# Products for the attention maximum: 128 rows of contraction, or two chunks on 64 rows each

### What does this kernel compute?

```python
x = x + _L0_xcond_ref(_layernorm(x), ctx_2048, ctx_2048, itok)     # x, ctx: (4, 512, 512)
# in it, for each sample b and head h (q, k, v: 64 x 512):
s = SCALE * jnp.log(k_length)
attn = jnp.einsum('bhdq,bhdk->bhqk', qh, kh)                       # contraction over d = 64
attn = jax.nn.softmax(s * attn, axis=-1)
out = jnp.einsum('bhqk,bhdk->bhdq', attn, vh)
x = x + _L0_ffn_ref(_layernorm(x), gate_w, w1, w2, w3, sw1, sw2, sw3)
```

### Which lines change?

The query's low part moves to rows 64 to 127 of `q_lo`, and the rounded keys of `k_h1` to the same rows; the row of the maximum and the row of ones move to row 0, and rows 1 to 63 are zero. The products for the maximum take 64 rows: chunk 0 (and 2) multiplies `q_hi` rows 0 to 63 by `k_hl` rows 0 to 63 (rounded k), chunk 1 (and 3) multiplies `q_hi` rows 64 to 127 by `k_h1` rows 64 to 127 (rounded k again). Before, one product over 128 rows contracted rounded q with rounded k and with the low part of k. The low scores contract 128 rows where they contracted 96.

```diff
-    q_f = sb("q_f", [DH, L])
+    q_f = sb("q_f", [P, L])
@@ gpsimd, queries
-            nc.gpsimd.tensor_scalar(q_f[:, :], xd[p][0:DH, :], rstd[p][0:DH, 0:1], rstd[p][0:DH, 1:2], ALU.mult,
+            nc.gpsimd.tensor_scalar(q_f[DH:P, :], xd[p][DH:P, :], rstd[p][DH:P, 0:1], rstd[p][DH:P, 1:2], ALU.mult,
                                     ALU.add).then_inc(qf_made, 1)
-            nc.gpsimd.tensor_tensor(q_lo[p][0:DH, :], q_f[:, :], q_hi[p][0:DH, :].bitcast(F32),
+            nc.gpsimd.tensor_tensor(q_lo[p][DH:P, :], q_f[DH:P, :], q_hi[p][DH:P, :].bitcast(F32),
                                     ALU.subtract).then_inc(qlo_made, 1)
@@ scalar, highs and max_row
-            nc.scalar.activation(k_h1[p][0:DH, :], kd[p][0:DH, :], ACT.Copy).then_inc(kh1_made, 1)
+            nc.scalar.activation(k_h1[p][DH:P, :], kd[p][DH:P, :], ACT.Copy).then_inc(kh1_made, 1)
-            nc.scalar.activation(q_lo[p][DH:DH + 1, :], ps_max[0:1, 0, :], ACT.Copy).then_inc(row_made, 1)
+            nc.scalar.activation(q_lo[p][0:1, :], ps_max[0:1, 0, :], ACT.Copy).then_inc(row_made, 1)
@@ tensor, max_scores
-            pe.wait_ge(klo_made, 2 * i + p + 1)
+            pe.wait_ge(khi_made, 2 * i + p + 1)
+            pe.wait_ge(kh1_made, 2 * i + p + 1)
             pe.wait_ge(qhi_made, 2 * i + p + 1)
...
-            for j in range(2):
-                last = nc.tensor.matmul(ps_max[:, j, :], q_hi[p][:, bass.ts(2 * half + j, P)], k_hl[p][:, :],
-                                        start=True, stop=True)
+            for j, k_high in enumerate((k_hl[p], k_h1[p])):
+                last = nc.tensor.matmul(ps_max[:, j, :], q_hi[p][head_rows[j], bass.ts(2 * half + j, P)],
+                                        k_high[head_rows[j], :], start=True, stop=True)
@@ tensor, scores_high
+            pe.wait_ge(klo_made, 2 * i + p + 1)
@@ tensor, scores_low
-                last = nc.tensor.matmul(ps_s[:, c, :], chunk_keys(k_h1[p], c, 96), q_lo[p][0:96, :],
+                last = nc.tensor.matmul(ps_s[:, c, :], chunk_keys(k_h1[p], c, P), q_lo[p][:, :],
                                         start=False, stop=True)
```

More of the change, by code:

```diff
@@ L493, in _ @@
         for p in range(2):
-            nc.vector.tensor_copy(q_lo[p][DH:96, :], zeros_f[DH:96, :])
-            nc.vector.tensor_copy(k_h1[p][DH:96, :], zeros_f[DH:96, :]).then_inc(consts_made, 1)
+            nc.vector.tensor_copy(q_lo[p][0:DH, :], zeros_f[0:DH, :])
+            nc.vector.tensor_copy(k_h1[p][0:DH, :], zeros_f[0:DH, :]).then_inc(consts_made, 1)
         dve.wait_ge(consts_made, 4)
         for p in range(2):
-            nc.vector.tensor_scalar(k_h1[p][DH:DH + 1, :], zeros_f[DH:DH + 1, :], 1.0, None,
+            nc.vector.tensor_scalar(k_h1[p][0:1, :], zeros_f[0:1, :], 1.0, None,
                                     ALU.add).then_inc(consts_made, 1)
```

### What did one profiled run look like?

One profiled execution on the slowest core, in us unless ns is written; L12 is line 12 of the kernel. 1 busy time (PEld: TensorE's weight loads), 2 busy tenths in 40 slices (PEclk: granted clock), 3 DMA queues, 4 the chain that ended last, 5 costly groups with the idle time before them and its releaser, 6 DMA issues.

```text
span 696.8 us, 13079 instructions
## 1 busy us (share of the span) xinstructions
PE 643.6 (92%) x3644; PEld 521.5 (75%) x3644; DVE 577.0 (83%) x933; ACT 396.3 (57%) x568; POOL 341.7 (49%) x434
## 2 busy tenths in 40 slices
PE   3799999999999988999979999999999999999881
PEld 2465656566666625999969999999999999999870
DVE  5478899999999876887588989989989889895793
ACT  4677788788887763112246566566565565664100
POOL 5467778787887540063213543442434435312534
PEclk9899999999999998999999999999999999999996
DMA  6463444443434520303669999999999999972776
GB/s 208 124 205 106 128 132 127 127 129 118 154 108 140 192 84 8 125 1 91 215 178 303 296 290 294 300 293 296 276 314 282 292 303 302 283 230 88 250 239 250
DMA packets 90846, 137.34 MB, mean 197 GB/s; under 512 B 11096, under 2 KB 51032, under 8 KB 90816
## 3 DMA queue, kind: packets, MB, share of 16 engines
q1 hardware_dynamic: 83456, 112.84, 52.4%
q0 software_dynamic: 7360, 24.12, 10.3%
HBM read 99.70 MB, written 20.97 MB: 173 GB/s over the span
## 4 chain that ended last, share of the span: by engine, by line
PE 50%; DVE 5%; DMA 3%; issue 2%; POOL 1%; SPq 1%; ACT 0%; POOLq 0%; DVEq 0%; ACTq 0%
PE ps_h L1404 11%; PE ps_h L1405 11%; PE ps_h L1406 10%; PE ps_y L1421 6%; PE ps_y L1422 6%; PE ps_y L1423 5%; DVE x L1324 1%; DMA w_f<-in_L_ffn_w_dram 1%; PE ps_y L1431 1%; DMA xt<-ys 1%; DMA x_rows<-xn,slots_in 1%; SPq L45 1%; DVE x_lo L1147 1%; POOL x_rows L1003 0%; DVE g_f L1160 0%
## 5 line engine op out<-in xcount | busy, mean ns | idle before, releaser
L1404 PE MATMUL ps_h<-x_hi,w_hi 128*128 128x256 f32 x744 | 210.5, 283 | 6.8 <-DVE x_lo L1147 6.7
L1405 PE MATMUL ps_h<-x_lo,w_hi 128*128 128x256 f32 x744 | 209.9, 282 | 0.0
L1406 PE MATMUL ps_h<-x_hi,w_lo 128*128 128x256 f32 x744 | 209.0, 281 | 0.0
L1404 PEld LDWEIGHTS ps_h<-x_hi,w_hi 128*128 128x128 f32 x744 | 134.3, 181 | 8.9 <-DVE x_lo L1147 7.5
L1405 PEld LDWEIGHTS ps_h<-x_lo,w_hi 128*128 128x128 f32 x744 | 134.0, 180 | 1.2
L1406 PEld LDWEIGHTS ps_h<-x_hi,w_lo 128*128 128x128 f32 x744 | 134.8, 181 | 0.0
L683 PE MATMUL ps_o<-probs,v_t 128*128 128x512 f32 x256 | 119.8, 592 | 0.0
L1013 POOL DMA_INDIRECT ys<-y_sb,slots_out x46 | 50.6, 1100 | 99.6 <-ACT y_sb L1089 85.5
L524 DVE TENSOR_REDUCE qmax<-ps_max 128x2 fp32r<-128x1024 f32 x64 | 78.3, 1224 | 16.0 <-PE ps_max L639 13.7
L86 DVE TENSOR_TENSOR w_lo<-w_f,w_hi 128x1408 fp32r<-128x1408 f32 x50 | 79.0, 1618 | 7.2 <-ACT w_hi L75 6.4
L1078 ACT ACTIVATE silu<-ps_h 128x256 f32<-128x256 f32 (+1 forms) x93 | 33.9, 373 | 78.0 <-PE ps_h L1406 77.3
(11 more groups left out here) (148 smaller groups left out, 1180.0 us busy)
## 6 DMA issues: line engine op xcount, KB each, us to landing
w_f<-in_L_ffn_w_dram SPq DMA_DIRECT2D x46, 704.0 KB
w_f<-in_L_ffn_w_dram SPq DMA_DIRECT2D x23, 512.0 KB, 4.7
xt<-x_rows SPq DMA_DIRECT2D x184, 64.0 KB, 5.8
xd<-in_x_dram SPq DMA_DIRECT2D x64, 128.0 KB, 2.6
kd<-in_ctx_dram SPq DMA_DIRECT2D x64, 128.0 KB, 2.6
xt<-ys SPq DMA_DIRECT2D x12, 512.0 KB, 5.3
w_f<-in_L_ffn_w_dram SPq DMA_DIRECT2D x23, 192.0 KB, 5.7
k_rows<-in_ctx_dram SPq DMA_DIRECT2D x64, 64.0 KB, 2.0
```

Of the source, the lines that this page charges most:

```text
L1404: nc.tensor.matmul(acc, hi[:, c, cols], x_hi[b][:, c, :], start=c == 0, stop=False)
L1405: nc.tensor.matmul(acc, hi[:, c, cols], x_lo[b][:, c, :], start=False, stop=False)
L1406: last = nc.tensor.matmul(acc, lo[:, c, cols], x_hi[b][:, c, :], start=False, stop=c == KC - 1)
```

### What were the times without the change?

| | before |
|---|---|
| median of 3 runs | 698.32 us |
| profiled execution, its own time | 698.72 us |
| its span | 696.8 us |
| PE matmul busy | 643.6 us (92%) |
| DVE busy | 577.0 us (83%) |
| ACT busy | 396.3 us (57%) |
| POOL busy | 341.7 us (49%) |
| PE busy in 100 to 180 us | 77.78 of 80 us |
| DVE busy in 100 to 180 us | 73.98 of 80 us |
| ACT busy in 100 to 180 us | 65.67 of 80 us |
| POOL busy in 100 to 180 us | 63.47 of 80 us |
| L639 (maximum's products) | 128 matmuls, 52.0 us busy, mean 488 ns |

### Faster or slower?

New time over old: 1.0032, so close to no change.

The changed kernel took 699.55 us, the median of 20 runs, and the kernel before 696.95 us, the median of 20 runs beside it: a ratio of 1.0032, with a 95% interval of 1.0019 to 1.0044. That ratio is about 2.2 us (the medians themselves lie 2.6 us apart), small but clear of the noise. A gain of 1 us, to 697.3 us, had been forecast.

The account below looks back on a forecast made before the run. It took GpSimd, gapless over 14.24 us for two heads, to set the pace. Faster maxima could take at most its 10.7 us of waits for VectorE; it counted 1 us gained: 697.3 us, range 692.5 to 701.0.

Parts of the forecast that it names:

- TensorE doesn't set the pace in the steady state: Attention stage: GpSimd goes through two heads' 14.24 us without waiting for another engine, so TensorE's saving wouldn't move the end.
- a pair costs TensorE 0.27 us instead of 0.54: Attention's 64 maximum pairs: if the row halves overlap, each costs 0.27 us instead of 0.54, TensorE giving up 17 us.
- The way to slower that was named: Attention: switching between 128-row and 64-row products stops TensorE, 0.27 us more a pair, 709 us; slower by over 0.5%: 0.12.
- 6 us of slack: TensorE's slack before the maximum, about 0.38 us in every second step, to be taken off the 17 us of stops.
- GpSimd's list keeps its length on the upper rows: Attention stage: GpSimd's two query operations move to the upper partitions at the same size, 64x512, adding nothing to its list.

### Why the forecast failed

**That TensorE doesn't set the pace in the steady state: right for the kernel before, and only for it.** GpSimd's gapless 14.24 us for two heads did hide TensorE, whose own list was 6.64 us a head. With GpSimd's subtraction for the low part of k cut from 512 to 64 columns, the kernel before became 0.9% faster, and the price of the change rose from 0.3% to 1.2%. By this a longer list of TensorE could show; that a shorter one would not have shown was never run.

**That a pair costs TensorE 0.27 us instead of 0.54, 17 us less over 64 pairs: the step that failed.** The overlap came, the two products start together, and with both on the same half, so that nothing overlaps, the kernel took 714.75 us, 2.4% over the kernel before. But the forecast counted only the pair and put its neighbours at nothing. From start to start the two pairs of a head became 0.28 us shorter and the groups beside them 0.74 us longer, and at each passage between 128-row and 64-row products the next weights were loaded only when their product started. TensorE's list grew from 6.64 to 7.11 us a head where it had been forecast to shrink by 0.54. This longer list is the main cause of the loss, by the steps: two heads of TensorE's work became 14.22 us, as long as GpSimd's 14.24 us, where there had been a slack of almost 1 us; GpSimd then waited for VectorE's statistics in 13 places where it had been 3, the average step of the last 20 heads went from 7.08 to 7.16 us, and the attention ended 2.0 us later. With all products back on 128 rows the steps near the start fell to 6.79 and 6.69 us and the last 20 to 7.11; with one pair of two on the halves they were 6.95 and 7.13. With GpSimd's subtraction cut short, the changed kernel ran at 7.11 us a head, TensorE's list, and was still 0.3% slower than the kernel before. The times themselves don't bear out the share: with all products back on 128 rows the ratio was 1.0020 (1.0003 to 1.0037), not apart from the changed kernel's 1.0032.

**The way to slower that was named, a stop between the two kinds of products: the right mechanism, oversized in its effect.** It was put at 709 us, and the price on TensorE, 0.27 us a pair net of everything, is near what was measured (0.47 us for the two pairs of a head). Its 17 us were expected to show less 6 us of slack. About 2.2 us did: TensorE's slack was 7.08 - 6.64 = 0.44 us a head on average, so by an estimate from these figures 32 x 0.44 = 14 us of the 32 x 0.47 = 15 us fitted into it. That slack could have been read: steps of 6.66 us near the start beside 6.96 and 7.28 us, 7.12 on average, later.

**That GpSimd's list keeps its length on the upper rows, and nothing else changes: not quite.** With the products on 128 rows but the tiles in their new places, the kernel was at a ratio of 1.0020 (1.0003 to 1.0037), so part of the loss, a good third by the steps (0.03 of 0.08 us a head) and perhaps more by the times, isn't the row halves'. In that kernel GpSimd's two query operations took 0.875 and 1.290 us on the upper rows, where they had taken 0.864 and 1.280, and its gapless work for two heads 14.29 us where it had been 14.24: enough for the 0.03 us a head, though no run moved these operations alone. The 128 rows of the low scores are cleared: 0.95 us against 0.94. ScalarE's copy on the upper rows, moved alone, left the time at a ratio of 0.9990 (0.9973 to 1.0008). What makes up the rest of the measured time is open.

### What carries over to other kernels?

Count the passages between products on parts of the array and full-height products, here 0.92 us for four of them, and set that against the overlap, here 0.45 us for two pairs: in this kernel a pair of 512 columns was too short to pay for its two passages. Four such products in a row would have half the passages; no run tried it. And a gapless engine tells which list is longest, not by how much: read each engine's list for one unit of work where that engine waits for none, and compare it with the step, before a change to an engine "off the path" is called free.

### What did the runs show that I had not expected?

- Two 64-row products of 512 columns on different halves start together and take 0.43 us until the next group; on the same half, 0.66 us.
- The weights of a 64-row product among 128-row ones, and of the 128-row product behind it, are loaded 0.00 to 0.01 us ahead of it; the 128-row products at the same places had them 0.21 to 0.23 us ahead, in three places of four.
- Where ScalarE writes changes when the next of its operations starts. After the rounding of the queries on 128 rows, the copy of the keys to rows 0 to 63 starts 0.70 to 0.73 us later and the same copy to rows 64 to 127 0.82 to 0.85 us, in all the kernels that were profiled. After a copy to rows 64 to 127, a row written to row 64 starts 0.53 us later and one written to row 0 0.65 us. Why isn't known.
- GpSimd's two operations on 64 x 512 elements took 0.875 and 1.290 us on rows 64 to 127 and 0.864 and 1.280 us on rows 0 to 63. With all products on 128 rows, GpSimd's gapless work for two heads took 14.29 us with the upper rows and 14.24 with the lower.
